# First block's up product with plain split weights instead of Strassen's seven sums

**Profiler page.** The page is one execution under the profiler, slowest core; times in us unless marked ns, Lnnn a source line. Parts: engine busy times, 40 slices in busy tenths (PEclk is TensorE's granted clock), DMA queues, the critical chain, the costliest instruction groups (busy, mean ns, idle before and its releaser), DMA issues. The chain is left out here.

```text
span 2136.4 us, 31511 instructions
## 1 busy us (share of the span) xinstructions
PE 1803.1 (84%) x13235; PEld 1211.6 (57%) x13235; DVE 1311.8 (61%) x2230; ACT 724.8 (34%) x908; POOL 285.1 (13%) x207
## 2 busy tenths in 40 slices
PE   6333276459999999999999999999999999999992
PEld 3121165325586558755884578557855686568640
DVE  7689777734477547844684469545864486448504
ACT  4654344522144213521352225322432234214301
POOL 2110100001102110211031103110211021111201
PEclk9665587779999999999999999999999999999996
DMA  7454677576476656765666566665776477656642
GB/s 269 162 172 143 234 283 291 192 263 201 176 244 225 202 192 223 242 200 174 228 232 207 193 231 232 207 197 213 244 232 188 169 256 227 197 185 224 230 180 69
DMA packets 97631, 450.21 MB, mean 211 GB/s; under 512 B 14226, under 2 KB 14290, under 8 KB 67794
## 3 DMA queue, kind: packets, MB, share of 16 engines
q1 hardware_dynamic: 75282, 398.91, 52.6%
q10 hardware_dynamic: 22208, 49.29, 9.2%
HBM read 394.40 MB, written 53.77 MB: 210 GB/s over the span
## 5 line engine op out<-in xcount | busy, mean ns | idle before, releaser
L1223 PE MATMUL banks<-arena 128*128 128x256 f16 x6720 | 752.3, 275 | 96.7 <-DVE arena L1410 65.8
L1253 PE MATMUL banks<-arena 128*128 128x512 f16 x3360 | 754.0, 381 | 39.6 <-DMA arena<-weight_stream 39.6
L1223 PEld LDWEIGHTS banks<-arena 128*128 128x128 f16 x6720 | 659.0, 99 | 186.9 <-DVE arena L1410 51.9
L1253 PEld LDWEIGHTS banks<-arena 128*128 128x128 f16 x3360 | 322.7, 98 | 405.0 <-DMA arena<-weight_stream 39.9
L1521 DVE TENSOR_TENSOR arena<-banks,arena 128x512 f32<-128x512 f32 x80 | 55.3, 691 | 284.5 <-PE banks L1253 284.5
L873 POOL TENSOR_TENSOR arena<-arena 128x256 f32<-128x256 f32 x128 | 139.2, 1117 | 667.2 <-DMA arena<-in_x 667.2
L1410 DVE TENSOR_TENSOR arena<-banks,arena 128x512 f32<-128x512 f32 x200 | 137.9, 689 | 135.6 <-PE banks L1223 128.9
L1452 DVE TENSOR_TENSOR arena<-arena 128x768 f16<-128x768 f32 (+1 forms) x160 | 191.2, 1236 | 20.8 <-ACT arena L1014 11.2
L1144 PE MATMUL wide_bank<-arena 128*128 128x512 f16 (+7 forms) x1344 | 173.8, 286 | 0.0
L1144 PEld LDWEIGHTS wide_bank<-arena 128*128 128x128 f16 x1344 | 118.0, 98 | 67.5
L855 POOL TENSOR_TENSOR arena<-arena 128x1024 f16<-128x1024 f32 (+1 forms) x32 | 52.5, 1642 | 734.4 <-ACT arena L948 369.0
(11 more groups left out here) (208 smaller groups left out, 1539.1 us busy)
## 6 DMA issues: line engine op xcount, KB each, us to landing
arena<-weight_stream SPq DMA_DIRECT2D x224, 1280.0 KB, 6.0
weight_stream<-arena SPq DMA_DIRECT2D x20, 1792.0 KB, 6.9
arena<-k_padded ACTq DMA_DIRECT2D x64, 512.0 KB, 6.3
arena<-in_x SPq DMA_DIRECT2D x68, 256.0 KB, 5.1
out<-arena SPq DMA_DIRECT2D x64, 256.0 KB, 3.5
arena<-in_x ACTq DMA_DIRECT2D x60, 256.0 KB, 6.7
arena<-in_L_ffn_up_w SPq DMA_DIRECT2D x4, 2048.0 KB, 22.9
arena<-in_L_ffn_down_w SPq DMA_DIRECT2D x2, 4096.0 KB, 13.9
```

What stands on the lines that cost most here:

```text
L1223: ins = pe.matmul(o, wt[:, a, k, :], ops[:, A_OP[i], m, k, :], start=(i < 3 and k == j == 0), stop=(k == 3 and j == 2), skip_group_check=True)
L1253: ins = pe.matmul(o, hops[:, u, A_OP[i], a, g * P:g * P + P], wt[:, m, :], start=(i < 3 and u == n == 0), stop=(u == UNITS - 1 and n == 2) ...
```

**Old kernel.**

| what | value |
|---|---|
| time, median of 3 (lowest to highest) | 2140.24 us (2139.84 to 2144.79) |
| the profiled execution: its time, its span | 2138.27 us, 2136.4 us |
| TensorE matmul busy | 1803.1 us, 84% of the span |
| VectorE / ScalarE / GpSimd busy | 1311.8 / 724.8 / 285.1 us |
| mean granted clock of TensorE | 0.929 of full speed |
| `weight_stream` stores / loads by SyncE's queue | 20 of 1792 KB, 6.9 us / 224 of 1280 KB, 6.0 us (median from issue to landing) |

**Computes.**

```python
y = irfft(rfft(u * mask) * rfft(K));  y = (y + u * mask * D) * mask      # per row of 1024
logits = y @ gate_w                    # 1024 x 8, the two largest are summed to s
h = relu(y @ up_w) ** 2                # up_w 1024 x 2048
shared = h @ down_w                    # down_w 2048 x 1024
routed = (((y @ fc1_w) @ expert_w) * s) @ fc2_w      # 1024x512, 512x512, 512x1024
out = x + layernorm(shared + routed) * ln_gamma + ln_beta
```

**Change tried.** The first block's up product is computed plainly: the new `first_unit` multiplies by the four blocks B11, B12, B21, B22 of a unit's weights (960 matmuls of 256 columns for the ten units, where the seven products have 840), straight from `split_stage`, five places in the ring's SBUF space. ScalarE takes each of its results from PSUM. Three of the four splits of a unit are stored for later blocks; the four sums of up are formed from a second load of up (and of `w1`, kept in DRAM), beside the first block's down product. Down's preparation stays beside the first block's up product, in two parts with stores of their own. In the startup, the sums of squares of down's and fc2's rows come from TensorE as the diagonal of a product of the bf16 upper halves; ScalarE's 16 `down_square` are gone, and all 16 squares of up stand among the w1 chunks. Up is loaded in rows of 128 values. The first tile's scale and split, and the first load of the convolution's slab, move into the startup.

```diff
-        down_raw = arena.view(RING + 8192, F32, KT, L)
+        down_raw = [arena.view(Q_AT + 8192 * k, F32, 2, L) for k in range(2)]
         fc2_raw = arena.view(Q_AT, F32, CL, L)
-        up_raw = arena.view(HOPS, F32, KT, 2 * L)
-        w1_raw = arena.view(R_AT, F32, KT, LAT)
+        up_raw = up_raw_view(arena)
+        w1_raw = arena.view(R_AT, F32, 2, 2, KT, P)
+        slab = arena.view(SLAB, F16, 2, 2, L)
...
-            for k in range(4):
-                sp.dma_start(up_raw[:, 2 * k:2 * k + 2, :],
-                             up_w.rearrange("(c p) m -> p c m", p=P)[:, 2 * k:2 * k + 2, :]).then_inc(up_in[k], 16)
+            for k in range(KT):
+                for half in range(2):
+                    rows = up_w[k * P:k * P + P, half * L:half * L + L]
+                    sp.dma_start(up_raw[:, :, half, k, :], rows.rearrange("p (v m) -> p v m", m=P)).then_inc(up_in[k], 16)
...
-            sp.wait_ge(ring_full, 16)
-            down_rows = down_w.rearrange("(c p) m -> p c m", p=P)
-            sp.dma_start(down_raw, down_rows[:, 0:KT, :]).then_inc(down_in[0], 16)
+            for d in range(KT):
+                sp.wait_ge(grams, 1 if d < 2 else d)
+                rows = down_w[2 * d * P:2 * (d + 1) * P, :]
+                sp.dma_start(down_raw[d % 2], rows.rearrange("(c p) m -> p c m", p=P)).then_inc(down_in[d % 2], 16)
+            sp.wait_ge(ring_free, 16)
+            sp.dma_start(w1_dram.ap(), w1_raw.rearrange("p w h k m -> p w (h k m)")).then_inc(w1_out, 16)
...
-            for c in range(6):
-                down_square(c)
...
-            for c in range(6, KT):
-                down_square(c)
-            for j in range(KT, 2 * KT):
-                up_square(j)
-            for c in range(KT, CI):
-                down_square(c)
...
+            def gram(o, rows, first, last):
+                high = rows.bitcast(BF16)[:, 1::2]
+                for g in range(KT):
+                    m = high[:, g * P:g * P + P]
+                    ins = pe.matmul(o, m, m, start=(first and g == 0), stop=(last and g == KT - 1))
+                return ins
...
+            def down_gram(d):
+                pe.wait_ge(down_in[d % 2], 16 * (d // 2) + 16)
+                for c in range(2):
+                    ins = gram(gram_ps[:, 1, :], down_raw[d % 2][:, c, :], d == c == 0, d == KT - 1 and c == 1)
+                ins.then_inc(grams, 1)
...
+            dve.wait_ge(x_masked, 1)
+            link(dve.tensor_reduce(amax[:, 0:1], x0, AX.X, ALU.max, apply_absolute_value=True))
+            power_scale(dve, link, tau[:, 0:1], amax[:, 0:1], 2.0 ** 14)
+            dve.sem_inc(tau_ready, 1)
+            dve.wait_ge(x_hi, 1)
+            dve.scalar_tensor_tensor(out=backwards(arena, 1), in0=x0.rearrange("p (k m) -> p k m", k=KT),
+                                     scalar=tau[:, 0:1], in1=backwards(arena, 0), op0=ALU.mult,
+                                     op1=ALU.subtract).then_inc(x_lo, 1)
...
+            dve.wait_ge(grams, 1 + KT)
+            link(dve.tensor_tensor(diag, gram_ps, id16[:, :].unsqueeze(1).to_broadcast([P, 2, P]), ALU.mult))
+            dve.tensor_reduce(row_sums, diag, AX.X, ALU.add).then_inc(diag_summed, 1)
...
+        split_stage = [arena.view(RING + 8192 * k, F16, 4, 2, 512) for k in range(5)]
+        down_raw = [arena.view(at, F32, 4, 512) for at in (XR, SLAB)]
+        down_three = [arena.view(R_AT + 6144 * k, F16, 3, 2, 512) for k in range(2)]
+        down_four = arena.view(GB, F16, 4, 2, 512)
+        sum_raw = arena.view(GB, F32, 4, 512)
+        sum_four = arena.view(RING, F16, 4, 2, 512)
...
+        FIRST = ((("down", 0), ("split", 5), ("down", 1), ("split", 6)), (("down", 2), ("split", 7), ("down", 3), ("split", 8)),
+                 (("down", 4), ("split", 9), ("down", 5)), (("down", 6), ("down", 7)), (("down", 8), ("down", 9)))
...
+            def store_split(u):
+                sp.wait_ge(split_lo, u + 1)
+                at, k = first_row(u), (u + 1) % 5
+                src = split_stage[k].rearrange("p b a m -> p b (a m)")
+                sp.dma_start(wst.ap()[:, at:at + 7:6, :], src[:, 0:2, :]).then_inc(split_stored[k], 16)
+                sp.dma_start(wst.ap()[:, at + 10:at + 11, :], src[:, 3:4, :]).then_inc(split_stored[k], 16)
...
+            def store_down(d):
+                at = 70 + d
+                sp.wait_ge(three_lo, d + 1)
+                src = down_three[d % 2].rearrange("p b a m -> p b (a m)")
+                sp.dma_start(wst.ap()[:, at:at + 1, :], src[:, 0:1, :]).then_inc(three_stored[d % 2], 16)
+                sp.dma_start(wst.ap()[:, at + 30:at + 51:20, :], src[:, 1:3, :]).then_inc(three_stored[d % 2], 16)
+                sp.wait_ge(four_lo, d + 1)
+                src = down_four.rearrange("p b a m -> p b (a m)")
+                sp.dma_start(wst.ap()[:, at + 20:at + 61:20, :], src[:, 0:3, :]).then_inc(four_stored, 16)
+                sp.dma_start(wst.ap()[:, at + 10:at + 11, :], src[:, 3:4, :]).then_inc(four_stored, 16)
+
+            def load_sum(u):
+                if u == 0:
+                    sp.wait_ge(four_stored, 32 * UNITS)
+                else:
+                    sp.wait_ge(sum_lo, u)
+                if is_routed(u):
+                    sp.dma_start(sum_raw.rearrange("p b m -> p (b m)"), w1_dram.ap()[:, u - ROUTED[0], :]).then_inc(sum_in, 32)
+                    return
+                dst = sum_raw.rearrange("p (h q) (k m) -> p h (q k) m", h=2, k=4)
+                for half in range(2):
+                    c0 = half * L + up_unit(u) * P
+                    sp.dma_start(dst[:, half], up_w.rearrange("(k p) m -> p k m", p=P)[:, :, c0:c0 + P]).then_inc(sum_in, 16)
+
...
+            load_down(0)
+            load_down(1)
+            for p in range(5):
+                for kind, k in FIRST[p]:
+                    if kind == "split":
+                        store_split(k)
+                    else:
+                        store_down(k)
+                        if k + 2 < UNITS:
+                            load_down(k + 2)
+                        if k == 7:
+                            load_weights(0, 14)
+            load_weights(0, 15)
+            load_weights(0, 16)
+            load_sum(0)
+            for gi in range(17, GROUPS):
                 load_weights(0, gi)
-            sp.wait_ge(x_lo, 4)
-            sp.wait_ge(convolved, 8)
-            load_raw(UNITS)
-            load_raw(UNITS + 1)
...
+            def split_high(u):
+                k = (u + 1) % 5
+                if u >= 5:
+                    act.wait_ge(u0_prod, 2 * (u - 5) + 2)
+                    act.wait_ge(split_stored[k], 32)
+                act.activation(split_stage[k][:, :, 0, :], split_raw(u), ACT.Copy, scale=up_scale(u)).then_inc(split_hi, 1)
...
+            def four_high(d):
+                if d:
+                    act.wait_ge(four_stored, 32 * d)
+                act.wait_ge(four_diff, d + 1)
+                act.activation(down_four[:, :, 0, :], down_raw[d % 2], ACT.Copy, scale=down_scale(d)).then_inc(four_hi, 1)
...
+            def sum_high(u):
+                if u == 0:
+                    act.wait_ge(u0_prod, 2 * UNITS)
+                    act.wait_ge(split_stored[0], 64)
+                else:
+                    act.wait_ge(sum_stored, 48 * u)
+                act.wait_ge(sum_diff, u + 1)
+                act.activation(sum_four[:, :, 0, :], sum_raw, ACT.Copy, scale=up_scale(u)).then_inc(sum_hi, 1)
...
+                dst = Hq[:, s, lo:lo + 2, :].rearrange("p c m -> p (c m)")
+                if is_routed(u):
+                    act.activation(dst, bank[2 * (u % 3) + k], ACT.Copy).then_inc(u0_ev, 1)
+                else:
+                    act.activation(dst, bank[2 * (u % 3) + k], ACT.Relu, scale=s_c).then_inc(u0_ev, 1)
...
+            def first_unit(u):
+                pe.wait_ge(split_lo, u + 1)
+                wt = split_stage[(u + 1) % 5].rearrange("p b a (k m) -> p b a k m", k=4)
+                for half in range(2):
+                    if u == 0 and half == 0:
+                        pe.wait_ge(masked, 8)
+                        pe.wait_ge(u_ready, 8)
+                        pe.wait_ge(op_loX, 2)
+                    if u == 0 and half:
+                        pe.wait_ge(op_loY, 2)
+                    if u >= 3:
+                        pe.wait_ge(u0_ev, 2 * (u - 3) + half + 1)
+                    for n in range(2):
+                        acc = bank[2 * (u % 3) + half][:, n * 2 * P:n * 2 * P + 2 * P]
+                        for q in range(2):
+                            o = ((1, 2), (3, 0))[half][q]
+                            for k in range(4):
+                                for j, (a, m) in enumerate(((0, 0), (0, 1), (1, 0))):
+                                    ins = pe.matmul(acc, wt[:, 2 * n + q, a, k, :], ops[:, o, m, k, :],
+                                                    start=(q == k == j == 0), stop=(q == 1 and k == 3 and j == 2),
```

(165 more changed lines are left out.)

671 lines of the change are left out of this document (308 added, 363 removed).

**Outcome.** About level: a run takes 0.34% more time than it did.

The changed kernel takes 2147.7 us (median of 6, 2144.46 to 2149.42), before 2139.73 us (median of 6): a ratio of 1.0034, 95% interval 1.002 to 1.0048. It is slower by about 8 us, where 85 us less were forecast. The profiled execution of after has a span of 2146.0 us and took 2147.82 us, at a mean granted clock of 0.936.

What follows compares the result with a forecast made beforehand. Before the second block, TensorE was taken to wait for weight preparation, with VectorE setting the up product's stretch. Gains of 65 and 50 us minus 30 us gave 85 us less: 2055 us, range 2015 to 2095 us.

Steps and rivals of the forecast that it cites:

- The stretch from the first transposes to the up product: First block, 138 us before: five splits without round trip, a four-tile chain at 18 us each, about 73 us; gain 65 us.
- The up product's stretch: First block, up to down product, 192 us before: VectorE still sets about 140 us; gain 50 us.
- The 39.6 us that TensorE stood for stored down weights: Before the down product: this wait mostly goes, since the first weight groups are stored and loaded earlier.
- The startup: Before the transposes: ScalarE loses squares, but up's 128-value rows and longer down loads may cost as much; counted as zero.
- The first down product: First block: ten sums, each 13 to 15 us in series, weight groups queued behind on SyncE; 30 us longer.
- The strongest way to slower: Short-row loads hold startup back 50 us, serial sums stretch down product by 80 us; near 2155 us; slower given 0.05.

**Why the prediction was wrong.**

The main cause of the slower time is the first block's down product, which took 236.7 us instead of 123.1 us because up's sums, the four sums of each unit's weight blocks that the later blocks' Strassen products need, were put beside it. Ten times, a load of the unit's weights, four differences, a rounding, a low part and a store follow one another through one set of buffers, every 20.7 us on average, and three instruction streams (VectorE, ScalarE and SyncE's queue) stand in turn for that chain with work that TensorE needs behind them; the product and the sums hold each other up. With the sums left out wholly the kernel took 2048.9 us, 4.3% less than before.

- **The stretch from the first transposes to the up product** was forecast to shrink by 65 us, since up's sums, low parts and the round trip through DRAM leave it. It went from 138.1 to 75.7 us, 62.4 us less. Right, in size and mechanism.
- **The up product's stretch** was forecast to shrink by 50 us to about 140 us, set by VectorE. VectorE did set it, but it took 157.3 us, 34.7 us less than before. The term left out was VectorE's standing still: it was busy for 122.1 us and waited 34.4 us for ScalarE's roundings, a hand-over for every split, every low part and every unit. The 39.6 us that TensorE stood for stored down weights ahead of the down product, which were to go for the most part, became 27.6 us: by the code it now stands for ScalarE's copies of the last up results, which end at 348.6 us behind the rounding of down's last unit.
- **The startup** was counted as zero. It became 6.1 us shorter, for reasons that no run isolates.
- **The first down product** was forecast to grow by 30 us. This is the step that failed: it grew by 113.6 us. The prediction had the chain of a sum nearly right (13 to 15 us; a round that nothing else held up took 16.0 us) and named the weight groups queued behind it. It gives no working for the 30 us; ten such rounds end to end, 130 to 150 us, just fit in 123 + 30 us. What it missed is that the rounds do not run freely beside the product. They took 20.7 us on average, up to 35.9 us, with 24.0 us from the first load to the first store and 20.5 us behind the last. Every stream that takes part works in the order of its program: VectorE stands for the loads (55.2 us) with evictions and masking behind it, ScalarE stands for the differences (116.4 us in this stretch) with its copies for TensorE's convolutions behind it, and SyncE's queue stands for the low parts (145.1 us) with the down weights behind it. TensorE in turn waited 91.1 us, and the same matmuls took 23.8 us more at a mean granted clock of 0.78 instead of 0.98.

On VectorE, ScalarE and GpSimd: the Trainium skill, Perfetto Trace Analysis, section "Tensor Engine Instruction (MATMUL, LD_WEIGHTS)", calls their queues strictly first in, first out. The trace agrees for ScalarE: a copy of 1.0 us whose input TensorE had finished at 461.7 us ran at 479.3 us, behind a rounding that had stood 15.9 us for VectorE's differences.

The growth of 113.6 us came apart like this. Without the sums the stretch was 136.6 us: 13.5 us belong to the rest of the change in that stretch, early weight groups that came late (11.4 us of waits) and a start at the lower clock among them. With the sums' arithmetic, its loads and stores taken out of the chain, it was 181.6 us, and with the traffic beside it but untied 181.9 us: 45 us for arithmetic that stands in the order of VectorE and ScalarE, nothing more for the bytes. Of these 45 us, 24.7 are waits for ScalarE's copies, 10.8 waits for the second block's first weights, which stand behind the last sum, and 8.6 more matmul time at a granted clock of 0.86 instead of 0.95. The last 54.8 us appear only when arithmetic waits for the load and the next load and the store wait for the arithmetic, with the weight loads queued behind them.

Three narrower explanations fell. With the sums' loads and stores on GpSimd's queue, so that no down weights stood behind them, the kernel took 2150.6 us: the order in SyncE's queue alone is not the cause. With the roundings on VectorE, so that ScalarE took no part, it took 2141.7 us: ScalarE alone is not the cause either, although TensorE's waits for it fell from 46.1 to 2.7 us. In both, TensorE's waits moved to another follower and a round stayed about as long, 21.7 and 20.0 us. With the loads and stores in place and the arithmetic gone it took 2060.9 us: the traffic, in rows of 512 bytes, adds 14.2 us to the stretch by itself and is not the main cause either.

The strongest way to slower that the prediction named was a first down product longer by 80 us together with a startup longer by 50 us. The first came, larger still; the second did not. That its 2155 us lies near the measured 2147.7 us is therefore luck.

What stays open: it was not tried whether a second buffer for the sums' load would win the 54.8 us with all work in place; the 54.8 us are from a kernel that computes all ten sums from one load. Nor was it tried to free two followers at once, or to place the sums elsewhere in the order of VectorE and ScalarE.

**What to carry to other kernels.**

Before side work moves beside a stretch that TensorE fills, take the length of one serial round of it (load, each hand-over, store), multiply by the rounds, and compare with the stretch. Here ten rounds of 16.0 us stood beside 123.1 us, and the side work set the pace although VectorE was busy for only 47% and ScalarE for 21% of the stretch. Then list every in-order stream that waits in the round and what the critical engine needs from behind that wait. Here untying arithmetic from loads and stores shortened the stretch by 54.8 us, while freeing only one of the streams made it 0.3 us longer or 6.5 us shorter.

**What the runs showed of the hardware.**

Loading up in pieces of 512 bytes in SBUF, by 16 DMA instructions, was slower than in pieces of 8 KB by four; which of the two makes the difference was not tried apart. In the stretch of 20 to 40 us, which in both kernels is mostly this load, the queues moved 422 GB/s before and 301 GB/s after (view by stretches, before and after):

```profile
20.00:40.00 20.00, 19.10 (x60) 8.96 (x60) 15.88 (x28) 9.91 (x17) 5.79 (x1) 1.00 1.02 422
```

```profile
20.00:40.00 20.00, 19.21 (x60) 9.32 (x60) 15.30 (x29) 11.47 (x17) 0.00 (x0) 1.00 1.17 301
```

The Trainium skill, DMA: Bandwidth & Descriptors, section "Specifications", gives 512 bytes as enough for the full rate; these two rows do not show that for pieces of exactly 512 bytes.

The same rounding of 128x2048 values to fp16 with a scale took 2.00 us on ScalarE and 1.29 us as one instruction of VectorE, by lines in the run with the roundings on VectorE:

```profile
L1578 DVE TENSOR_SCALAR arena<-arena,scales 128x2048 f16<-128x2048 f32 x10 | 12.9, 1286 | 1.1
```
